# A row added to x inside the attention sums, a bias folded into the batch norm's mean row, and a scaling moved to ScalarE

**Trace summary.** How to read it: one execution, slowest core, us unless ns; L and a number is a source line. 1 busy time by engine, 2 the same in 40 slices (tenths; PEclk the granted TensorE clock), 3 DMA queues, 4 the chain that set the end, 5 groups by cost and what they waited for, 6 DMA issues and landing times. The chain is left out here.

```text
span 8714.5 us, 147478 instructions
## 1 busy us (share of the span) xinstructions
PE 5897.7 (68%) x31217; PEld 4269.9 (49%) x31217; DVE 4466.8 (51%) x11124; ACT 2090.5 (24%) x5244; POOL 5189.0 (60%) x5395
## 2 busy tenths in 40 slices
PE   6656557777448888557288887699955555555554
PEld 5544446666336656346266665344434444444443
DVE  7544434444346666569466666322245555455555
ACT  1112222222235555222155553112200000200000
POOL 2777757777467777227677776000047777277774
PEclk6677767676568888789688887899977777777776
DMA  2000010000134444210043434233333333333334
GB/s 72 2 2 14 14 18 8 8 8 8 29 102 106 107 105 107 38 34 4 15 105 104 106 104 88 119 146 156 144 115 103 103 104 103 73 104 103 104 103 100
DMA packets 605973, 651.18 MB, mean 75 GB/s; under 512 B 442484, under 2 KB 490176, under 8 KB 598848
## 3 DMA queue, kind: packets, MB, share of 16 engines
q0 software_dynamic: 223808, 444.16, 19.8%
q1 hardware_dynamic: 382080, 206.08, 8.1%
HBM read 465.81 MB, written 172.97 MB: 73 GB/s over the span
## 5 line engine op out<-in xcount | busy, mean ns | idle before, releaser
L1822 POOL DMA_INDIRECT sum_rows<-rows,sum_idx x3328 | 3169.1, 952 | 2222.7 <-DMA sum_idx<-c_by_dst_src_rel 986.8
L1887 PE MATMUL sum_ps<-sum_rows,sum_sel 128*128 128x256 f32 x3328 | 1223.3, 547 | 957.6 <-DMA sum_rows<-rows,sum_idx 957.6
L1887 PEld LDWEIGHTS sum_ps<-sum_rows,sum_sel 128*128 128x128 f32 x3328 | 937.4, 289 | 1244.0 <-issue 943.9
L1995 PE MATMUL sum_ps<-sum_rows,sum_sel 128*128 128x264 f32 (+1 forms) x3328 | 1261.0, 514 | 312.2 <-DVE layer_acc L2040 288.5
L1863 DVE TENSOR_TENSOR c_acc<-c_acc,sum_ps 128x256 f32 x1664 | 701.0, 421 | 1030.9 <-PE sum_ps L1887 889.0
L1995 PEld LDWEIGHTS sum_ps<-sum_rows,sum_sel 128*128 128x128 f32 x3328 | 694.6, 240 | 730.5 <-DVE layer_acc L2040 380.1
L388 POOL DMA_INDIRECT slots_by_src<-place_stage,place_idx x784 | 778.9, 994 | 375.9 <-issue 234.4
L388 POOL DMA_INDIRECT slots_by_dst<-place_stage,place_idx x832 | 820.3, 986 | 292.9 <-issue 251.5
L2032 DVE TENSOR_TENSOR sum_rows<-sum_rows 128x256 f32<-128x256 f32 x1664 | 699.6, 421 | 549.7 <-DMA sum_rows<-rows,sum_idx 548.7
L2283 PE MATMUL proj_ps<-proj_w,proj_h_t 128*128 128x512 f32 x1960 | 851.6, 594 | 0.1
L2040 DVE TENSOR_TENSOR layer_acc<-layer_acc,sum_ps 128x264 f32 (+1 forms) x1664 | 709.1, 426 | 254.1 <-issue 142.9
(11 more groups left out here) (356 smaller groups left out, 9038.7 us busy)
## 6 DMA issues: line engine op xcount, KB each, us to landing
rows<-proj_stage SPq DMA_DIRECT2D x49, 2560.0 KB
sum_rows<-rows,sum_idx POOLq DMA_INDIRECT x3328
place_own<-layer_att SPq DMA_DIRECT2D x832, 4.0 KB
slots_by_dst<-place_stage,place_idx POOLq DMA_INDIRECT x832
slots_by_src<-place_stage,place_idx POOLq DMA_INDIRECT x784
sum_own<-layer_pair SPq DMA_DIRECT2D x416, 8.0 KB
sum_own<-layer_pair SPq DMA_DIRECT2D x416, 4.0 KB
rows<-place_rows SPq DMA_DIRECT2D x49, 128.0 KB
```

The lines of the kernel that those rows point to most:

```text
L1822: pool.indirect_dma_start(rows[:, j % 2, u, 0:D], None, table_dram, bass.IndirectOffsetOnAxis(ap=idx[:, j, u:u + 1], axis=0)).then_inc(s_g ...
L1887: pe.matmul(ps[:, u % BANKS, 0:D], sel[:, j % 2, u, :], rows[:, j % 2, u, :], start=True, stop=True).then_inc(s_agg, 1)
L1995: pe.matmul(ps[:, BANK0 + u % BANKS, 0:W], sel[:, j, u, :], rows[:, j % 2, u, 0:W], start=True, stop=True).then_inc(s_agg, 1)
```

**Timings so far.**

- Median of 3 runs: 8710.43 us (8710.09 to 8714.0)
- Profiled execution, own time: 8716.27 us
- Its span: 8714.5 us
- Busy PE: 5897.7 us (68%)
- Busy VectorE (DVE): 4466.8 us (51%)
- Busy ScalarE (ACT): 2090.5 us (24%)
- Busy GpSimd (POOL): 5189.0 us (60%)

**Reference program.**

```python
# layer 0: h is relu(layernorm(x)); edges with self loops
out = segment_sum(xh[src] * alpha[:, :, None], dst).reshape(N, H * D) + bias
mean = jnp.mean(out, axis=0)
var = jnp.var(out, axis=0)
out = (out - mean) * jax.lax.rsqrt(var + BN_EPS) * gamma + beta
x = x + (out + h)
# layer 1
out = segment_sum(alpha[:, :, None] * x_h[col], row).reshape(num_nodes, -1) + bias
x = x + out
# layer 3
out = segment_sum(norm[:, None] * h[src], dst) + bias     # norm = dinv[src] * dinv[dst]
x = x + relu(out)
```

**Modification.**

- `gather_sum_attention` takes a row (layer 0's beta, layer 1's bias), broadcast to all partitions, and VectorE adds it to `c.x` in 26 slices of columns (6 the first, 10 each of the others), one in every fourth group, over all 49 tiles.
- `softmax_mean` no longer adds a bias. `batch_norm_add` no longer adds beta; it computes bias - (mean + bias) in two operations on one row, and adds that row where it subtracted the mean.
- In `finish` ScalarE scales tile by tile (49 instructions), and VectorE keeps the bias and the last step.

```diff
@@ -1889,8 +1889,12 @@
                 groups4(pe, SG, body)
 
 
-def gather_sum_attention(nc, c, name, order, gather_idx, table_dram, heads, gathered):
-
+def gather_sum_attention(nc, c, name, order, gather_idx, table_dram, heads, gathered, row_dram):
+
+
+    FEW = 10
+    FIRST = D - (SG // 4 - 1) * FEW
+    assert 0 < FIRST <= FEW
 
     H = heads
     W = D + H
@@ -1904,7 +1908,9 @@
         own = s.sb("own", [P, 4, U, 2 * H])
         z = s.sb("z", [P, U, H])
         y = s.sb("y", [P, U, H])
+        row = s.sb("row", [P, D])
         ps = s.psum("ps", [P, 8, 512])
+        s_row, s_x = s.sem("row"), s.sem("x")
         tr = ps[:, 0:2, :].rearrange("p b (u e) -> p (b u) e", u=4)
         look = ps[:, 2, 0:U * 2 * H].rearrange("p (u h) -> p u h", u=U)
         s_idx = [s.sem(f"idx{k}") for k in range(4)]
@@ -1916,6 +1922,8 @@
         with nc.Block() as block:
             @block.sync
             def _(sp):
+                sp.dma_start(row[:, :], row_dram.partition_broadcast(P)).then_inc(s_row, 16)
+
                 def stage_pairs(g, j):
 
                     wait(sp, s_look, g - 3)
@@ -2055,7 +2063,18 @@
                         if 3 <= u < 7 and following is not None:
                             weigh(following, u - 3)
 
+                def add_row(at):
+                    dve.tensor_tensor(c.x[:, :, at], c.x[:, :, at], row[:, at].unsqueeze(1)
+                                      .to_broadcast([P, NT, at.stop - at.start if isinstance(at, slice) else FEW]),
+                                      ALU.add).then_inc(s_x, 1)
+
                 def body(g, j):
+                    if j == 3:
+                        if isinstance(g, int):
+                            dve.wait_ge(s_row, 16)
+                            add_row(slice(0, FIRST))
+                        else:
+                            add_row(bass.ds((g - 7) // 4 * FEW + FIRST, FEW))
                     if started(g, 1):
                         group(g - 1, j - 1, following=g)
                     else:
@@ -2066,21 +2085,17 @@
                 for u, tile in enumerate(tile_registers(nc, dve, order, SG - 1, 1), PACK):
                     add(SG - 1, u, tile)
                 dve.wait_ge(s_acc, ST)
-
-
-def softmax_mean(nc, c, name, heads, bias_dram):
+                dve.wait_ge(s_x, SG // 4)
+
+
+def softmax_mean(nc, c, name, heads):
 
     H = heads
     with ExitStack() as ctx:
         s = Scope(nc, ctx, name)
-        bias = s.sb("bias", [P, D])
         den = s.sb("den", [P, NT, H])
-        s_b, s_v = s.sem("b"), s.sem("v")
+        s_v = s.sem("v")
         with nc.Block() as block:
-            @block.sync
-            def _(sp):
-                sp.dma_start(bias[:, :], bias_dram.partition_broadcast(P)).then_inc(s_b, 16)
-
             @block.vector
             def _(dve):
                 ch = Chain(dve, s_v)
@@ -2088,17 +2103,14 @@
                 ch.step(dve.reciprocal(den[:, :, :], den[:, :, :]))
                 a4 = c.acc[:, :, 0:D].rearrange("p t (h d) -> p t h d", h=H)
                 ch.step(dve.tensor_tensor(a4, a4, den[:, :, :].unsqueeze(3).to_broadcast([P, NT, H, D // H]), ALU.mult))
-                dve.wait_ge(s_b, 16)
-                ch.step(dve.tensor_tensor(c.acc[:, :, 0:D], c.acc[:, :, 0:D],
-                                          bias[:, :].unsqueeze(1).to_broadcast([P, NT, D]), ALU.add))
-
-
-def batch_norm_add(nc, c, name, gamma_dram, beta_dram):
+
+
+def batch_norm_add(nc, c, name, gamma_dram, bias_dram):
 
     with ExitStack() as ctx:
         s = Scope(nc, ctx, name)
         gamma = s.sb("gamma", [P, D])
-        beta = s.sb("beta", [P, D])
+        bias = s.sb("bias", [P, D])
         mean = s.sb("mean", [P, D])
         std = s.sb("std", [P, D])
         eps = s.sb("eps", [P, 1])
@@ -2112,7 +2124,7 @@
             @block.sync
             def _(sp):
                 sp.dma_start(gamma[:, :], gamma_dram.partition_broadcast(P)).then_inc(s_b, 16)
-                sp.dma_start(beta[:, :], beta_dram.partition_broadcast(P)).then_inc(s_b, 16)
+                sp.dma_start(bias[:, :], bias_dram.partition_broadcast(P)).then_inc(s_b, 16)
 
             @block.tensor
             def _(pe):
@@ -2152,16 +2164,17 @@
                 ch.step(dve.memset(eps[:, :], EPS))
                 dve.wait_ge(s_sum, FULL)
                 ch.step(dve.tensor_scalar(mean[:, :], ps[:, 0, 0:D], 1.0 / N, None, ALU.mult))
-                dve.tensor_tensor(acc, acc, rows(mean), ALU.subtract).then_inc(s_dev, 1)
+                dve.wait_ge(s_b, 32)
+                ch.step(dve.tensor_tensor(mean[:, :], mean[:, :], bias[:, :], ALU.add))
+                ch.step(dve.tensor_tensor(mean[:, :], bias[:, :], mean[:, :], ALU.subtract))
+                dve.tensor_tensor(acc, acc, rows(mean), ALU.add).then_inc(s_dev, 1)
                 dve.wait_ge(s_sq_mm, NT)
                 dve.tensor_scalar(std[:, :], ps[:, 1, 0:D], 1.0 / N, None, ALU.mult).then_inc(s_var, 1)
                 dve.wait_ge(s_std, 1)
-                dve.wait_ge(s_b, 32)
                 ch.step(dve.reciprocal(std[:, :], std[:, :]))
                 ch.step(dve.tensor_tensor(std[:, :], std[:, :], gamma[:, :], ALU.mult))
                 dve.wait_ge(s_dev, 1)
                 ch.step(dve.tensor_tensor(acc, acc, rows(std), ALU.mult))
-                ch.step(dve.tensor_tensor(acc, acc, rows(beta), ALU.add))
                 ch.step(dve.tensor_tensor(c.x[:, :, :], c.x[:, :, :], acc, ALU.add))
 
 
@@ -2311,7 +2324,7 @@
     with ExitStack() as ctx:
         s = Scope(nc, ctx, name, last=True)
         bias = s.sb("bias", [P, D])
-        s_b, s_v, s_part, s_out = s.sem("b"), s.sem("v"), s.sem("part"), s.sem("out")
+        s_b, s_scaled, s_biased, s_part, s_out = (s.sem(x) for x in ("b", "scaled", "biased", "part", "out"))
         with nc.Block() as block:
             @block.sync
             def _(sp):
@@ -2324,16 +2337,22 @@
                 sp.dma_start(out_dram[(NT - 1) * P:N, :], c.x[0:LAST, NT - 1, :]).then_inc(s_out, 16)
                 sp.wait_ge(s_out, 16 * (NT // PARTS + 1))
 
+            @block.scalar
+            def _(act):
+                for t in range(NT):
+                    act.activation(c.acc[:, t, 0:D], c.acc[:, t, 0:D], ACT.Copy, scale=c.dinv[:, t:t + 1]) \
+                        .then_inc(s_scaled, 1)
+
             @block.vector
             def _(dve):
-                ch = Chain(dve, s_v)
                 dve.wait_ge(s_b, 16)
-                for t in range(0, NT, PARTS):
+                for i, t in enumerate(range(0, NT, PARTS)):
                     acc = c.acc[:, t:t + PARTS, 0:D]
                     x = c.x[:, t:t + PARTS, :]
-                    ch.step(dve.tensor_tensor(acc, acc, c.dinv[:, t:t + PARTS].unsqueeze(2).to_broadcast([P, PARTS, D]),
-                                              ALU.mult))
-                    ch.step(dve.tensor_tensor(acc, acc, bias[:, :].unsqueeze(1).to_broadcast([P, PARTS, D]), ALU.add))
+                    dve.wait_ge(s_scaled, t + PARTS)
+                    dve.tensor_tensor(acc, acc, bias[:, :].unsqueeze(1).to_broadcast([P, PARTS, D]), ALU.add) \
+                        .then_inc(s_biased, 1)
+                    dve.wait_ge(s_biased, i + 1)
                     dve.scalar_tensor_tensor(out=x, in0=acc, scalar=0.0, in1=x, op0=ALU.max, op1=ALU.add) \
                         .then_inc(s_part, 1)
 
@@ -2404,10 +2423,11 @@
                             row_idx)
                 c.acc = s.sb("acc", [P, NT, D + heads])
                 attention_nodes(nc, c, f"nodes{layer}", heads, rows, layer == 0, row_idx, maxima, cands)
-                gather_sum_attention(nc, c, f"sum{layer}", order, idx, rows, heads, gathered)
-                softmax_mean(nc, c, f"mean{layer}", heads, a[f"L{layer}_gnn_bias"])
+                gather_sum_attention(nc, c, f"sum{layer}", order, idx, rows, heads, gathered,
+                                     a["L0_gnn_beta" if layer == 0 else "L1_gnn_bias"])
+                softmax_mean(nc, c, f"mean{layer}", heads)
                 if layer == 0:
-                    batch_norm_add(nc, c, "bn0", a["L0_gnn_gamma"], a["L0_gnn_beta"])
+                    batch_norm_add(nc, c, "bn0", a["L0_gnn_gamma"], a["L0_gnn_bias"])
                 else:
                     add_nodes(nc, c, "add1", relu=False)
```

**After the run.** Run time went down by 0.52%.

Before the kernel took 8711.64 us (median of 5 runs, 8710.09 to 8714.7), after it 8665.4 us (median of 5, 8664.62 to 8671.2): 46.2 us less, ratio 0.9948, 95% interval 0.9933 to 0.9962. The two profiled spans, 8714.5 and 8663.5 us, lie 51.0 us apart, as the profiled execution of before, at 8716.27 us, was 4.6 us above its median.

A forecast was written before the change was run, and what follows sets the result against it. GpSimd's gathers were taken to pace the attention sums, and VectorE to be the path between them and in the last stage. Sum: 8710.4 - 39.7 + 0.9 - 12.5 + 1.5 = 8660.6 us, range 8655 to 8672 us.

The forecast's parts named there:

- Three whole passes removed, 39.7 us: Between the sums and the last stage: bias in both layers and beta in layer 0 leave VectorE's path, 13.2 us each.
- Two operations added on the mean row, 0.9 us: In the batch norm: two added one-row operations, each at most like a 421 ns multiply, give back about 0.9 us.
- The last stage, 12.5 us: In the last stage: seven VectorE operations of 2.02 us, 14.1 us, leave; only 12.5 us counted as gained.
- the discount of 1.6 us: In the last stage: stores must go out every 4.05 us instead of 6.1, so 12.5 of 14.1 us is gained.
- That ScalarE keeps ahead: In the last stage: ScalarE needs 2.9 us per part against VectorE's 4.05; its first part fits the 3.85 us bias wait.
- The slices of the row addition hidden in VectorE's waits: In the attention sums: 26 slices, 14 us per layer, stand in VectorE's 2.7 us idle time; GpSimd should hardly notice.
- The length of a slice: In the attention sums: 490 elements per partition take about 0.55 us, by the rate of the whole pass.
- An allowance of 1.5 us for both sums: In the attention sums: 1.5 us added in both together for the slices' effect on GpSimd.
- GpSimd's idle time never much above 0.3 us a gather: In the attention sums: gathers of 956 ns, about 300 ns of issue after each, no idle time much longer.
- The way to a slower kernel: In the attention sums: slices delay multiplies, GpSimd loses over 2 us at each of 52, about 8762 us; slower chance 0.01.

**Why the prediction was right, and which terms were off.**

The prediction was 8660.6 us with a range of 8655 to 8672 us; measured were 8665.4 us. The main cause of the gain is that VectorE's work between and behind the attention sums got shorter where nothing ran beside it. Three passes over 128 x 12544 values, 13.2 us each, are gone from between the stages: 39.8 us. That is read from the timelines; no run put a pass back alone. Seven scalings of 2.02 us in the last stage went to ScalarE: with that stage put back alone it took 52.4 us in place of 38.0, and the kernel 8671.63 us where the kernel before, on the same chip, took 8706.73 us.

- Three whole passes removed, 39.7 us: right. The steps of the timeline, from the division to the next stage and from the scaling to the last addition, are each 13.2 to 13.3 us shorter.
- Two operations added on the mean row, 0.9 us: right, 0.9 us.
- The last stage, 12.5 us: mis-sized, it was 14.2 us. The step that failed was the discount of 1.6 us (14.1 less 12.5) for stores that must go out every 4 us in place of every 6. The tail from VectorE's last operation to the end is 6.9 us in both kernels, though the core moved 172 GB/s in this stage in place of 125. So no stores had piled up ahead of the last ones. That ScalarE keeps ahead was right: it took 19.66 us for 49 tiles, 0.40 us a tile, where VectorE keeps 4.0 us per 7 tiles, and its first 7 tiles took about as long as the bias load, so VectorE starts 3.03 us into the stage in place of 2.89. The Trainium skill, on the page "VectorE: DVE Perf Modes" in the section on the TRN2 errata, gives a ScalarE instruction from SBUF 224 cycles beside one for each element; for 256 elements at its 1.2 GHz that is an estimate of 0.40 us, and this trace agrees, by the pace and not by the 0.49 us that a single instruction is recorded with.
- The slices of the row addition hidden in VectorE's waits: right in outcome, 34 us of work that cost nothing. With the 52 slices left out the two attention sums took 2180.3 us, with them 2180.9. With the same slices behind the loop they took 26.7 us more. In the loop, a group that has a slice waits 1.8 us for its gathered rows and one without 2.4 us (medians of both sums). But the reason given, that VectorE is idle there, is half of it, and the other half was luck: a gather that starts in the first part of a slice is held up (1.42 us in place of 0.95), however idle VectorE is, and only 3 of the 52 slices happened to do that. With each slice added twice, still inside the wait, 50 of 52 did, and the sums took 28.6 us more.
- The length of a slice: 0.66 us where 0.55 was forecast. The rate of the whole pass gives 0.52 us for 490 elements and leaves out what every operation costs once. From the 421 ns of a multiply over 256 elements and the 13,224 ns of the pass, a line gives the estimate of 0.15 us and 1.04 ns per element, 0.66 us for a slice, so the narrow strided form cost nothing extra.
- An allowance of 1.5 us for both sums: mis-sized, and put on the wrong thing. The sums got 3.0 us longer, and not by the slices. The row's load is issued ahead of the first index load on the same queue, and the first gather came 1.4 us later in each layer. With that load moved behind the first index loads, the first gathers were back at 2.5 us and the sums at 2177.9 us, the length of before. The prediction hadn't looked at the start of the stage.
- GpSimd's idle time never much above 0.3 us a gather: so it is, but for 14 gaps of 2.3 to 2.5 us, 33 us in all, before and after alike; the argument doesn't hang on them.
- The way to a slower kernel, GpSimd losing over 2 us at each slice because row slots come free late, 104 us in all (by the prediction's own terms 8763 us, not 8762): it didn't happen, GpSimd's gathers are busy for 1592.0 us with and without the slices. With each slice added twice GpSimd did lose 0.5 us at each place, but by gathers that took up to 1.43 us, and not by slots freed late.

By these terms the traces' change is -50.1 us, and the traces' spans differ by 51.0 us, where the prediction had -49.8. That closeness is in part luck: the last stage gave 1.7 us more than forecast and the sums cost 1.5 us more, and the two cancel. The medians differ by 46.2 us; the interval of the ratio reaches from 33 to 58 us, so the 5 us between forecast and median are within what was measured, and no cause is claimed for them.

**What to carry to other kernels.**

Look for whole passes of an engine that stand between stages, where nothing overlaps them, and ask which of their terms can be added to something that is not used until later: here a row added to `x` in small slices inside a loop whose pace another engine sets. Check the slack where the slice stands (here 2.3 us per group against 0.66 us), but slack is not enough: see also what the neighbour engine starts while the slice runs. Here a slice shorter than the 1.25 us from one gather to the next could slip between them, and two in a row (1.38 us) could not. Adding more work shows how near the edge is. And look at the new load's place in its queue: a load that isn't needed for 33 us cost 1.4 us because it stood ahead of the one that started the stage.

**What was not expected of the hardware.**

GpSimd's gathers took longer beside VectorE's additions, but not in proportion to them. One slice of 0.66 us in every fourth group left GpSimd's busy time at 1592.0 us, as with none; two in a row (1.38 us) raised it to 1619.1 us, four (2.78 us) to 1618.9 us. The gathers of 1.00 us or more, in place of 0.95, all start while VectorE runs one of two operations with both inputs in SBUF, its multiply of gathered rows or the row addition, and end a fixed time after that operation began: 1.23 to 1.25 us after a multiply of 0.42 us, 1.48 to 1.49 us after an addition of 0.66 us. It is as if the gather were held until 0.12 or 0.13 us before VectorE's end. That held for all 1135 gathers of 1.00 us or more, among 13,312 in eight kernels, and VectorE's additions from PSUM held up none. So it counts how many gathers start behind such an operation, and not how long VectorE works: 107 gathers of 1.00 us or more with one addition, 225 with two, 235 with four. The Trainium skill, on the page "SBUF — State Buffer" in the section "Who interferes with whom", says that a VectorE instruction with two SBUF inputs contends with a GpSimd instruction that reads SBUF, and that the one that starts second waits. The gathers here read their indices from SBUF, and the traces agree for those that start second, with 1.40 us for one that started 0.09 us into an addition.

A narrow slice (49 pieces of 10 elements) took 0.66 us alone and 0.575 us in a row of 26. The 1.05 ns per element of the whole pass (13.22 us / 12,544) give 0.52 us for its 490 elements, so the rate was a fair guide to a row of them, and too low for one alone.
